# The last half pair of causal attention: z left unsummed per head, a token-major output product, and the other sums turned beside it

## The diff under test

In the last half pair alone, z is no longer summed over the two halves of a bank. A bank of z (a pair of jobs, later a single job) is rounded by ScalarE and its low part made by VectorE straight from PSUM, and it becomes the stationary operand of a matmul whose moving operand is `wo_twice`: W_O's rows for one head, repeated on both row halves, with high and low part side by side (256 columns). The result has tokens on the partitions, is accumulated over both heads in PSUM (`last_acc`), and is added by VectorE into `res` in two parts (high and low), two token tiles at a time, and stored in four transfers. `acc` of batch 1 then holds pairs 0 to 6 only, and is transposed and added to `res` at the places of `k1` and `q0` in the last half pair; the blocks of batch 0 are turned at `wo` and `t0`. W_O for the last pair is loaded, transposed and split once more at the place of `wqkv`. The rows of the experts are gathered in another order (batch 1 first) and closer together in the last pair. The diff, without the semaphores and without most of the unchanged lines:

```diff
@@ -205,6 +205,7 @@
         z_lo = [sb(f"z_lo{j}", [P, BLK], F32R) for j in range(QB)]
+        wo_twice = sb("wo_twice", [P, 2, 2, D], F32R)
...
@@ -299,9 +303,11 @@
         OUTS = [int(n[1]) for n in MISC_ORDER if n[0] == "o"]
-        TURN_AT = {"wo": [1, 0]}
-        TURN_LATE = []
-        TURNS = [(b, j) for b in range(BATCH) for j in OUTS]
+        LAST = (PAIRS - 1, 1)
+        TURN_AT = {"k1": (1, 1), "q0": (1, 0), "wo": (0, 1), "t0": (0, 0)}
+        TURNS = [TURN_AT[name] for name in MISC_ORDER if name in TURN_AT]
+        LAST_Z = [(0, 2), (1, 3), (4,), (5,), (6,), (7,)]
+        LAST_OUT = [2, 1, 3, 0]
         PROJ = [[n for n in MISC_ORDER if n[0] != "o" and n != skipped] for skipped in ("wqkv", "wo")]
@@ -374,6 +380,21 @@
+        def last_z(n):
+            bank = z_bank[LAST_Z[n][0] % 2]
+            if n < 2:
+                j = 1 - n
+                return bank, z_hi[j][:], z_lo[j][:]
+            m = JOBS[LAST_Z[n][0]][1]
+            at, cols = (m % 2) * 2 * P, slice(m * 2 * P, (m + 1) * 2 * P)
+            return bank[:, at:at + 2 * P], q_parts[:, 0, cols], q_parts[:, 1, cols]
+        def last_acc(m):
+            bank = {3: ps_big[:, 0, 0:BLK], 2: ps_big[:, 0, BLK:2 * BLK], 1: ps_big[:, 1, 0:BLK], 0: ps_misc[:, :]}[m]
+            return bank.rearrange("p (t two d) -> p t two d", t=2, two=2)
@@ -439,6 +460,13 @@
+            def load_twice():
+                for h in range(2):
+                    w = W_O[:, (2 * PAIRS - 2 + h) * DH:(2 * PAIRS - 1 + h) * DH]
+                    for half in range(2):
+                        sp.dma_start(raw_qkv[:, h, half * DH:(half + 1) * DH], w).then_inc(twice_in, 16)
@@ -484,8 +512,10 @@
             def iteration(p, last):
+                wait(sp, proj_filled, proj_count(p - 1, 1, "wqkv"))
+                if last:
+                    load_twice()
                 if not last:
-                    wait(sp, proj_filled, proj_count(p - 1, 1, "wqkv"))
                     load_qkv(p + 1)
@@ -496,10 +526,14 @@
             for b, j in TURNS:
-                sp.wait_ge(out_made, turn_count(b, j))
-                g = QB * b + j
-                sp.dma_start(out_tiles[:, g * TPB:(g + 1) * TPB, :], res[:, g * TPB:(g + 1) * TPB, :]).then_inc(out_sent, 16)
-            sp.wait_ge(out_sent, 16 * TB)
+                if b == 0:
+                    sp.wait_ge(out_made, turn_count(b, j))
+                    sp.dma_start(out_tiles[:, j * TPB:(j + 1) * TPB, :], res[:, j * TPB:(j + 1) * TPB, :]).then_inc(out_sent, 16)
+            for n, m in enumerate(LAST_OUT):
+                sp.wait_ge(last_made, n + 1)
+                tiles = slice(QT + 2 * m, QT + 2 * m + 2)
+                sp.dma_start(out_tiles[:, tiles, :], res[:, tiles, :]).then_inc(out_sent, 16)
+            sp.wait_ge(out_sent, 16 * (QB + len(LAST_OUT)))
@@ -569,14 +603,18 @@
+            def y_tile(p, k):
+                return (QT + 2 * p + k % 2) % TT
-                t = 2 * p + k % 2
+                t = y_tile(p, k)
                 pool.indirect_dma_start(yg[k][:], None, y_dram, bass.IndirectOffsetOnAxis(pos_i[:, k // 2, t:t + 1], 0)).then_inc(yg_in[k], 16)
-                c, t = k // 2, 2 * p + k % 2
+                c, t = k // 2, y_tile(p, k)
                 pool.wait_ge(yg_in[k], 16 * (p + 1))
@@ -584,10 +622,11 @@
-                if s % 8 == 0:
-                    fetch_y(p, s // 8)
-                if s % 8 == 5:
-                    add_y(p, s // 8)
+                apart = 8 if p < PAIRS - 1 else 4
+                if s % apart == 0 and s < 4 * apart:
+                    fetch_y(p, s // apart)
+                if s >= 5 and (s - 5) % apart == 0 and s - 5 < 4 * apart:
+                    add_y(p, (s - 5) // apart)
@@ -617,7 +656,7 @@
                         s += 1
-                    if kind == "Z" and live:
+                    if kind == "Z" and live and (at, b) != LAST:
                         split_z(at, b, int(arg))
@@ -783,11 +822,36 @@
+            def round_twice():
+                act.wait_ge(twice_filled, 1)
+                nc.scalar.activation(wo_twice[:, :, 0, :], ps_misc[:, 0:2 * D].rearrange("p (h d) -> p h d", h=2), ACT.Copy).then_inc(twice_rounded, 1)
+            def round_last(n):
+                bank, hi, _ = last_z(n)
+                act.wait_ge(pv_done, pv_count(*LAST, LAST_Z[n][-1]))
+                if n < 2:
+                    act.wait_ge(o_ready, o_count(PAIRS - 1, 0, 1 - n))
+                else:
+                    act.wait_ge(stacked["q0"], 64 * 2 * PAIRS)
+                    act.wait_ge(stacked["q1"], 64 * 2 * PAIRS)
+                nc.scalar.activation(hi, bank, ACT.Copy).then_inc(last_rounded, 1)
                 for kind, arg, at, b, live in steps(ACT_ORDER, p):
-                    if not live:
+                    if (at, b) == LAST:
+                        if kind == "C" and arg == "wqkv":
+                            round_twice()
+                        if kind == "Z" and live:
+                            round_last({"0": 0, "1": 1, "2": 4, "3": 5}[arg])
+                        if kind == "C" and arg == "wo":
+                            round_last(2)
+                        if kind == "C" and arg == "t1":
+                            round_last(3)
+                    if not live or (at, b) == LAST and kind in "ZY":
                         continue
@@ -1038,21 +1102,50 @@
+            def split_twice():
+                dve.wait_ge(twice_rounded, 1)
+                nc.vector.tensor_tensor(wo_twice[:, :, 1, :], ps_misc[:, 0:2 * D].rearrange("p (h d) -> p h d", h=2),
+                                        wo_twice[:, :, 0, :].bitcast(F32), ALU.subtract).then_inc(twice_split, 1)
+            def split_last(n):
+                bank, hi, lo = last_z(n)
+                dve.wait_ge(last_rounded, n + 1)
+                nc.vector.tensor_tensor(lo, bank, hi.bitcast(F32), ALU.subtract).then_inc(last_split, 1)
+            def add_last(n, part):
+                m = LAST_OUT[n]
+                tiles = slice(QT + 2 * m, QT + 2 * m + 2)
+                if part == 0:
+                    dve.wait_ge(last_ready, n + 3)
+                    dve.wait_ge(out_made, turn_count(1, m // 2))
+                else:
+                    dve.wait_ge(last_added, n + 1)
+                nc.vector.tensor_tensor(res[:, tiles, :], last_acc(m)[:, :, part, :], res[:, tiles, :], ALU.add).then_inc((last_added, last_made)[part], 1)
                 g = QB * b + j
-                dve.wait_ge(res_done, 2 * TPB * (g + 1))
+                dve.wait_ge(res_done, 2 * TPB * ((g + QB) % TB + 1))
                 tiles = slice(g * TPB, (g + 1) * TPB)
                 for kind, arg, at, b, live in steps(DVE_ORDER, p):
-                    if kind == "C" and not live and (at, b) == (PAIRS - 1, 1):
-                        for j in TURN_AT.get(arg, []):
-                            add_x(0, j)
-                    if not live:
+                    if (at, b) == LAST:
+                        if kind == "C" and arg == "wqkv":
+                            split_twice()
+                        if kind == "C" and arg in TURN_AT:
+                            add_x(*TURN_AT[arg])
+                        if kind == "C" and arg == "wo":
+                            split_last(2)
+                        if kind == "Z" and arg in "01":
+                            split_last(int(arg))
+                    if not live or (at, b) == LAST and (kind == "Z" or arg[0] == "o"):
                         continue
@@ -1070,10 +1163,17 @@
                 iteration(p)
-            for j in TURN_LATE:
-                add_x(0, j)
-            for j in OUTS:
-                add_x(1, j)
+            split_last(3)
+            add_last(0, 0)
+            add_last(0, 1)
+            split_last(4)
+            add_last(1, 0)
+            split_last(5)
+            add_last(1, 1)
+            add_last(2, 0)
+            add_last(2, 1)
+            add_last(3, 0)
+            add_last(3, 1)
@@ -1251,7 +1351,9 @@
                     pe.wait_ge(pT_split, group_count(p, b * UPH + last_unit(job)))
-                    if job % 4 < 2:
+                    if job in (4, 5) and (p, b) == LAST:
+                        pe.wait_ge(last_split, job - 3)
+                    elif job % 4 < 2:
                         wait(pe, z_summed, z_count(p, b, 2 * (job // 4) + job % 2) - 2)
@@ -1296,10 +1398,41 @@
+            def fill_twice():
+                misc_free()
+                pe.wait_ge(twice_in, 16 * 4)
+                for h in range(2):
+                    ins = nc.tensor.transpose(ps_misc[:, h * D:(h + 1) * D], raw_qkv[:, h, :], ident[:])
+                ins.then_inc(twice_filled, 1)
+                last_misc.append((twice_split, 1))
+            def last_out(n):
+                job = LAST_Z[n][0]
+                h = JOBS[job][0]
+                _, hi, lo = last_z(n)
+                if n == 0:
+                    pe.wait_ge(twice_split, 1)
```

(43 more changed lines are left out.)

## What the kernel has to compute

```python
xn = layernorm(x)
# attention, per batch and head i
scores = where(tril, Q K^T, -1e10);  attn = softmax(scores / sqrt(64))
z   = attn @ V                                  # 1024 x 64 per head
out = concat(z over heads) @ W_O^T              # W_O is 128 x 1024
# experts: top 2 of 9 by softmax(xn @ Wr), weights normalized
ffn = sum_k w_k * (silu(xn @ Wg[e_k]) * (xn @ Wu[e_k])) @ Wd[e_k]
return x + out + ffn
```

## Where the time went without the edit

| | |
|---|---|
| Time, median of 3 runs | 742.21 us (741.68 to 744.53) |
| The profiled execution: its own time / its span | 743.36 us / 741.5 us |
| Mean granted TensorE clock of that execution | 0.971 of full speed |
| Busy over the span: PE, DVE, ACT, POOL | 95%, 85%, 76%, 66% |
| Chain that ended last: PE, DVE | 82%, 5% of the span |

### Its profile

The page is one execution under the profiler, slowest core; times in us unless marked ns, Lnnn a source line. Parts: engine busy times, 40 slices in busy tenths (PEclk is TensorE's granted clock), DMA queues, the critical chain, the costliest instruction groups (busy, mean ns, idle before and its releaser), DMA issues.

```text
span 741.5 us, 15019 instructions
## 1 busy us (share of the span) xinstructions
PE 703.1 (95%) x4853; PEld 608.5 (82%) x4853; DVE 628.1 (85%) x1390; ACT 565.7 (76%) x1311; POOL 487.9 (66%) x498
## 2 busy tenths in 40 slices
PE   7869999879999999999999999999999999999985
PEld 7649999758888888888888888888888888888873
DVE  7957777558999999999999999898999899999882
ACT  4635555458888888888888888888898888888861
POOL 5354444148686878778786878686868686868661
PEclk8879999979999999999999999999999999999996
DMA  8324632116162535435353526161708071716001
GB/s 233 101 81 98 156 90 57 38 39 150 43 151 61 123 75 115 98 85 118 72 118 69 127 63 145 39 155 34 168 14 180 10 175 23 161 38 141 5 19 43
DMA packets 53948, 68.78 MB, mean 93 GB/s; under 512 B 7312, under 2 KB 28144, under 8 KB 53872
## 3 DMA queue, kind: packets, MB, share of 16 engines
q1 hardware_dynamic: 51568, 63.09, 36.6%
q0 software_dynamic: 2304, 4.72, 2.7%
HBM read 12.73 MB, written 4.72 MB: 24 GB/s over the span
## 4 chain that ended last, share of the span: by engine, by line
PE 82%; DVE 5%; DMA 3%; POOL 3%; issue 2%; ACT 2%; SPq 1%; DVEq 0%; ACTq 0%; POOLq 0%
PE ps_big L1233 19%; PE ps_mid L1246 16%; PE ps_z L1265 7%; PE ps_z L1266 6%; PE ps_misc L1082 4%; PE ps_misc L1084 3%; PE ps_misc L1083 3%; DMA k_st<-k_parts 3%; PE ps_big L1265 3%; PE ps_big L1266 3%; PE ps_big L1171 3%; PE ps_big L1230 2%; PE ps_z L1194 2%; PE ps_z L1195 2%; PE ps_misc L1100 2%
## 5 line engine op out<-in xcount | busy, mean ns | idle before, releaser
L598 POOL TENSOR_TENSOR probs<-probs,rden 128x1024 f32<-128x1024 f32 (+7 forms) x256 | 290.6, 1148 | 134.3 <-DVE rden L1014 133.3
L1009 DVE TENSOR_REDUCE neg_max<-ps_big 128x1 f32<-128x1024 f32 (+7 forms) x256 | 192.3, 752 | 35.6 <-PE ps_big L1233 31.9
L768 ACT ACTIVATE pT_hi<-ps_mid 128x512 fp32r<-128x512 f32 (+3 forms) x384 | 181.6, 491 | 49.5 <-PE ps_mid L1246 45.2
L1233 PE MATMUL ps_big<-k_st,q_st 128*128 128x512 f32 (+2 forms) x768 | 207.9, 380 | 6.7 <-ACT probs L755 4.3
L1025 DVE TENSOR_TENSOR pT_lo<-ps_mid,pT_hi 128x512 fp32r<-128x512 f32 (+3 forms) x384 | 203.6, 545 | 7.9 <-ACT pT_hi L768 6.9
L755 ACT ACTIVATE probs<-ps_big,neg_max 128x1024 f32<-128x1024 f32 (+7 forms) x256 | 190.0, 742 | 21.0 <-DVE neg_max L1009 18.9
L1246 PE MATMUL ps_mid<-ident,probs 128*128 128x128 f32 x1152 | 176.2, 276 | 4.0 <-DVE pT_lo L1025 2.7
L1246 PEld LDWEIGHTS ps_mid<-ident,probs 128*128 128x128 f32 x1152 | 138.0, 142 | 27.0 <-issue 8.2
L1233 PEld LDWEIGHTS ps_big<-k_st,q_st 128*128 128x128 f32 x768 | 119.7, 195 | 11.4 <-ACT probs L755 4.7
L1265 PE MATMUL ps_z<-pT_hi,v_st 128*128 128x256 f32 x448 | 118.6, 297 | 0.3 <-DVE pT_lo L1025 0.3
L1266 PE MATMUL ps_z<-pT_lo,v_st 128*128 128x256 f32 x448 | 111.7, 281 | 0.0
(11 more groups left out here) (205 smaller groups left out, 1279.0 us busy)
## 6 DMA issues: line engine op xcount, KB each, us to landing
k_st<-k_parts SPq DMA_DIRECT2D x128, 256.0 KB
q_st<-q_parts SPq DMA_DIRECT2D x128, 128.0 KB, 2.3
y_dram<-y_sb SPq DMA_DIRECT2D x40, 64.0 KB
raw_gu<-in_L_ffn_Wg_dram SPq DMA_DIRECT2D x9, 176.0 KB, 3.1
raw_gu<-in_L_ffn_Wu_dram SPq DMA_DIRECT2D x9, 176.0 KB, 3.2
raw_d<-in_L_ffn_Wd_dram SPq DMA_DIRECT2D x9, 128.0 KB, 3.0
res<-in_L_attn_x_dram SPq DMA_DIRECT2D x4, 256.0 KB, 3.8
xn_dram<-xn SPq DMA_DIRECT2D x4, 256.0 KB, 3.0
```

What stands on the lines that cost most here:

```text
L598: pool.tensor_tensor(rows, rows, col.to_broadcast([P, width]), ALU.mult).then_inc(normed, 1)
L768: nc.scalar.activation(pT_hi[:, t:t + 2 * tiles - 1:2, :], ps_mid[:, bank, 0:tiles * P].rearrange("p (t q) -> p t q", t=tiles), ACT.Copy). ...
L1009: nc.vector.tensor_reduce(neg_max[:, n:n + 1], ps_big[:, n % 2, off:off + width], AX_X, ALU.max, negate=True).then_inc(max_done, 1)
L1233: ins = nc.tensor.matmul(ps_big[:, n % 2, c0:c1], w, k_st[half][h][:, part, c0 - off:c1 - off], start=part == 0 and not masked, stop=part ...
```

## A guess before measuring

The serial chain of engine handovers behind the last product with V was taken to bound the end; 8.1 us removed minus 1.0 us shift gives 7.1 us less, 735.1 us, 8 times in 10 between 733.0 and 738.3.

## On the chip

Run time went down by 0.94%.

| | before | after |
|---|---|---|
| Time, median (lowest to highest) | 743.37 us (741.68 to 744.72), 4 runs | 735.56 us (734.62 to 737.73), 4 runs |
| The profiled execution: its own time / its span | 743.36 / 741.5 us | 737.73 / 735.8 us |
| Ratio after to before, 95% interval | | 0.9906 (0.9878 to 0.9934) |

A forecast was written before the change was run, and what follows sets the result against it.

The forecast's parts named there:

- the shorter tail: Behind the last product with V: the tail of 11.9 us plus transfer loses about 8.1 us, four transposed blocks and their additions leaving it.
- two splits and seven additions: VectorE work of 0.42 us each, partly beside the last matmuls, setting the end about 3.8 us behind the last product with V.
- the last transfer: From the last addition to the end of the span: 2.7 us before, with no saving counted.
- the net shift of the last product with V: Work moved into the last half pair, partly falling into TensorE's holes, starts that product 1.0 us later, net.
- the denser gathers of GpSimd: In the last half pair: named among what could hold up scores, maxima and normalization at several handovers; no size of its own.
- the other side: Held-up last half pair and half clock in the shorter chain give back 8 us, ending at 743 us; within 0.5%: chance 0.08.
- 12 of the 32 new matmuls: In the last half pair: those placed ahead of or among V6 and V7, about 0.12 us each.
- waits on `ps_misc`: In the last half pair: added waits that could hold up scores, maxima and normalization; no size of their own.
- the shorter chain still runs at half clock: Behind the last product with V: TensorE still granted half its clock, part of the way to 743 us.

## Afterwards

### Why the prediction came true in time, and where its terms missed

The prediction was 735.1 us (733.0 to 738.3), and 735.56 us were measured. The mechanism is the one it named: behind the last product with V nothing overlaps, and the change takes most of a chain of handovers away. That tail, from the start of the last product with V to the end of the last addition into `res`, went from 11.88 to 3.06 us. Two terms were mis-sized, and they offset each other in part. That the time itself was met within 0.5 us is in part luck: the prediction started from the 742.21 us of before that it had, and the four runs beside the result have 743.37 us, from which its 7.1 us less would have given 736.3 us.

**The main cause, the shorter tail.** The prediction took 8.1 us off it. The runs gave 8.8 us, and they tell what each part is worth in the tail. With the product token-major and the other sums turned early, but z still moved, summed, rounded and split on three engines, the tail was 9.0 us (740.34 us against 742.76 us of before in the same comparison). With z unsummed but taken by whole banks of 512 columns it was 5.7 us (736.21 us against 744.01). In pieces of 256 columns it was 3.1 us (735.56 us against 743.37). So 2.87 of the 8.82 us come from the direct product and the early turns, 3.30 from leaving z unsummed, 2.65 from the pieces. The 3.30 us hold a second thing, which no run separates: the low part of z is made by VectorE (0.68 us for 512 columns) and no longer by GpSimd (1.26 us). These shares lean on a start that itself moves: the pieces put eight matmuls ahead of the last product with V, which starts 0.95 us later for them. Counted from the last row maximum to the end of the span, which is 25.28, 20.82, 18.08 and 16.39 us in the four kernels, the shares are 4.5, 2.7 and 1.7 us, and the last one is too small to show in the times.

**Mis-sized: "two splits and seven additions", 3.8 us.** Of these nine VectorE operations two were already over or under way when the last product with V started; one split and six additions of 0.42 us stood behind it, 2.9 us, and 3.06 us were measured. The prediction also took the last transfer to be as long as before (2.7 us). With 128 KB in place of 256 KB it took 735.8 - 733.57 = 2.2 us. The four other kernels that store 128 KB last have 2.2 to 2.3 us there, and the kernel with filler matmuls, which stores 256 KB, has 2.7.

**Mis-sized: the net shift of the last product with V, 1.0 us.** The trace has 3.58 us. Of these 2.03 had come about by 648 us, in code that does the same as before but for the order of the gathers; there the shifts of the seven kernels against the one before scatter from -3.4 to 2.0 us, so they are not put down to the change. The rest is its own: 0.88 us at the entry of the last half pair, 0.28 inside it, 0.39 behind the last row maximum, 1.55 in all. The missed part is the 0.88 us. The prediction named the denser gathers of GpSimd, but only in its way to the other side, at no price in the sum. With them spread as in the other pairs, and all else kept, the step vanished (0.02 us) and the kernel took 733.49 us; from the row maximum at 648 us to the end of the span it was 0.6 us shorter, and the rest of its lead is not put down to the gathers. The prediction also counted 12 of the 32 new matmuls ahead of or among the last two jobs with V. In the trace 24 stand ahead of the last product with V, 2.9 us of PE at 0.12 us each, and yet the last half pair and what follows it lost only 0.67 us (0.28 + 0.39): PE's holes took most of them, its idle time of 2.08 us in 8.20 having gone down to 0.08 in 8.80.

**The sum.** 8.82 + 0.46 (transfer) - 1.55 = 7.7 us, against 7.8 us between the medians. The prediction's 8.1 - 1.0 = 7.1 us came near because it took too little off and put too little on.

**The other side did not come.** The prediction's way to 743 us was that waits on `ps_misc` and the denser gathers hold up the last half pair and that the shorter chain still runs at half clock. The waits on `ps_misc` cost little: with the sums of batch 1 turned late, the last half pair was 0.40 us shorter. Nor did the shorter chain run at half clock: its window shows 0.96 where before it was 0.50. In the kernel before, the clock fell to 0.50, the lower of its two levels, after PE had been idle for 3.03 us behind the last product with V. Filler matmuls there held it at 0.93 on average over the end and made the old tail 2.0 us shorter, 741.60 us against 742.76 us. The prediction gave the clock no term of its own; what it gives back is part of the 8.8 us. The Trainium skill ("TensorE: Matmul & The Clock Gate", section "Part 1: The HAM clock gate") says that the throttled state is the default and activity releases it; the run with the filler matmuls agrees (0.93 against 0.50).

**Not settled.** Whether the new order of the gathers, apart from their density, costs anything: with order and density alone the kernel took 744.52 us against 742.76 us, ratio 1.0019 (0.9999 to 1.0040). The kernel with the new order at the old density differs from the one before in the whole rest of the change too; between the maxima at 291 and 648 us, where only the order differs, the six kernels with the new order lost from -0.3 to 2.7 us and the one with the old order and filler matmuls 1.0 us, which shows no cost of the order above the scatter.

### What to carry to other kernels

At the end of a kernel add up what has to run one after another, and not the busy time of each engine. A chain that passes four engines for each block can be cut by leaving out a step that the next matmul can do (here the summing of two halves), and then little but the work of the engine that finishes last is left. Piece size pays less than the tail shows, since matmuls moved forward push the last product back; measure from a landmark ahead of all that moved. And when a deadline makes an idle-looking engine do its side work more densely, look which other engine's input stands in its queue behind that work.

### What the runs showed of the hardware that was not expected

A copy of K takes 5.47 us of the chain of waits at the entry of the last half pair. TensorE's waits for such copies were between 1.7 and 4.1 us in all in the eight profiled executions, one of each kernel; that spread of 2.4 us is a third of the effect under study. The start scatters too: in the first 60 us the mean granted clock was 0.77, 0.83 or 0.89 in different executions, and the one with 0.89, the kernel with the gathers spread, was 3.4 us ahead of the whole change's by 291 us.
